# A fused state-space and local-attention block on 8 cores: LN(y) fused with its sum, epsilon on VectorE, a shifted copy on ScalarE, two loads held back, and a new order of steps with 48 warm-up products

## The chip, the cores and the metric

The kernel runs on the 8 cores of one Trainium2 chip. Each core computes two of the 16 sequences by itself, with all the weights; no core waits for another. The metric is the device time of the slowest core, in microseconds (us).

## What is computed

The input is 16 sequences of 512 tokens with 128 features, in float32. There are two residual stages, and each normalises its input and its result (LN is a layer normalisation without parameters):

```python
x = x + LN(ssd(LN(x)))        # one head, state 64, one chunk of 512 tokens
x = x + LN(ffn(LN(x)))        # two layers of attention and MLP

def ssd(x):                   # dt, B, C = split(x @ W_xproj.T); dt = softplus(dt + bias); A = -exp(A_log)
    return scan(x * dt, A * dt, B, C) + x * D
def layer(x):                 # DIM 128, 8 heads of 64, window 64
    h = shift_token(x)        # the upper 64 features come from the token before
    q, k, v = split(h @ wqkv)
    q, k = rotary_xpos(l2norm(q) * qs, l2norm(k) * ks)
    x = x + local_attention(q, k, v) @ wo      # own window and the one before
    h = LN(shift_token(x)) * lg + lb
    a, g = split(h @ w1 + b1)
    return x + (a * gelu(g)) @ w2 + b2
```

## The kernel before

A core holds its two sequences in SBUF for the whole run. z is the sequence (0 or 1), tokens lie in four blocks of 128 (m), and many steps treat a half of two blocks (h). The work is written as a list of some 960 named steps, `STEPS`. Each step belongs to one engine. The list `ORDER`, written out as numbers, says in which order the steps are issued; every engine runs through it and issues its own steps in that order, so an engine that waits for one step holds up all its later ones. `TILES` and `BANKS` give each TensorE result one of eight PSUM banks, and `free` makes TensorE wait until the bank's earlier content was read. `WARM_UPS` says how many products with zeros (128x512, bf16) TensorE runs ahead of a step, after it has its bank and before it waits for the step's operands: 7, 8, 5 and 3, together 23.

The state-space stage of a half is a chain over all engines: normalise x (`sn_stats` on VectorE, `sn_rstd` on GpSimd, `sn_apply` on VectorE), turn it (`turn_xn`, L780), project it (`ssd_tok` L788, `ssd_bc` L796), decay (`dt_abs`, `dt_log`, `decay`, `decay_tri`, `ssd_seg`, `seg_exp`), masked product (`mt`, `ssd_y`), state part (`ssd_off`, `y_off`). Then comes the normalisation of y with the residual sum, then that of the sum x1: again `sn_stats`, `sn_rstd`, `sn_apply`, with kinds "y" and "1". `sn_rstd` adds epsilon in one GpSimd instruction (L1392) and raises to the power -0.5 in a second (L1393); `ln_rstd` (L1384, L1385) does the same in the MLP and output normalisations. `sn_apply` of kind "y" scales two blocks (L1224) and adds them to the input (L1229).

The attention layers begin with `turn_x` (L681): the turned input is split into a rounded high part and a remainder for exact products. ScalarE copies the lower 64 partitions (`shift_lo`), VectorE the upper 64, one token further (L1149), and then forms both remainders (L1150, L1154). Projections are L598 to L600, scores L855, turned probabilities L862, `pv` L876, `wo` L885; `x_turn`, `turn_h`, `turn_hn`, `up` (L718 to L720) and `down` (L729) are the MLP. ScalarE copies and rounds weights (`w_hi`) and GpSimd forms their remainders (`w_lo`, L1380). ScalarE loads a function table whenever it goes between gelu and the exponentials.

SyncE issues the large loads in a fixed order: input 0, constants, input 1, rope tables (L540, 512 KB), first QKV weights (L542, 768 KB), then parameter rows, output and MLP weights, and later the copies of v between partitions. ScalarE's queue issues small rows at the start. `wx_turn` (L758 to L760) needs the projection rows, `rows` (L765, L766) needs the scale rows and b2.

## Time and profile before

| | us |
|---|---|
| two runs | 266.2 and 242.36, median 254.28 |
| the profiled execution's own time | 242.89 |
| its span, slowest core (core 1) | 241.0 |
| spans of the eight cores | 236.2 to 241.0 |
| busy: TensorE, VectorE, ScalarE, GpSimd | 216.0, 176.7, 172.9, 148.2 |

All times within the profile count from the start of the core's span. Busy times are of core 1. Two instructions of an engine may overlap in the record, so a row that groups two or more can be shorter than their sum.

### The profile page before, as it was taken

The page shows a single profiled execution, that of the slowest core. Times are in us where ns is not written, and L with a number is a line of the kernel's source. Part 1 is how long each engine was busy: PE and PEld are TensorE (multiplying, and loading weights), DVE is VectorE, ACT ScalarE, POOL GpSimd, SP SyncE. Part 2 cuts the span into 40 slices and gives each one's busy share as a digit, 9 for nine tenths or more (in the row PEclk, how much of TensorE's full clock was granted, in tenths as well). Part 3 has the DMA queues.
Part 4 walks back from the last instruction along what each step waited for, and adds up shares of the span by engine and source line. Part 5 has one row for each costly group of instructions (what it writes and reads, how often), then busy time and mean ns, then how long its engine had stood idle before and what let it go on. Part 6 is the DMA issues. An engine that isn't in the chain of part 4 may idle for free.

```text
span 241.0 us, 6122 instructions; the slowest of 8 cores (236.2 to 241.0 us)
## 1 busy us (share of the span) xinstructions
PE 216.0 (90%) x2036; PEld 175.2 (73%) x2036; DVE 176.7 (73%) x469; ACT 172.9 (72%) x538; POOL 148.2 (62%) x172
## 2 busy tenths in 40 slices
PE   5489949998999999999999999999999899979490
PEld 1368738676878887878987888789889779858270
DVE  6344899899979998689887769858667785643533
ACT  2055744486468999898989989799899799595220
POOL 1310266999776799975697796766396677150401
PEclk9999976999589999999999999999999999999997
DMA  5970004231000200000110310010200010010000
GB/s 133 286 223 2 3 1 119 55 87 27 0 3 0 62 10 22 15 11 4 44 46 0 71 42 3 16 32 0 46 4 1 3 45 4 1 42 26 22 3 22
DMA packets 7649, 9.25 MB, mean 38 GB/s; under 512 B 776, under 2 KB 5442, under 8 KB 7618
## 3 DMA queue, kind: packets, MB, share of 16 engines
q1 hardware_dynamic: 7460, 8.79, 13.8%
q8 instruction: 17, 0.28, 0.5%
q14 instruction: 14, 0.11, 0.1%
q10 hardware_dynamic: 158, 0.07, 0.1%
HBM read 4.66 MB, written 0.52 MB: 22 GB/s over the span
## 4 chain that ended last, share of the span: by engine, by line
PE 68%; DVE 12%; ACT 8%; issue 6%; DMA 3%; ACTq 1%; POOL 1%; POOLq 0%; DVEq 0%
PE shared L855 10%; PE shared L876 7%; PE shared L751 6%; PE shared L862 5%; PE shared L885 5%; PE shared L598 4%; PE shared L729 4%; PE shared L599 4%; PE shared L600 4%; DMA sq<-in_L_ffn_b_dram 3%; PE shared L847 2%; PE shared L718 2%; PE shared L720 2%; PE shared L719 2%; ACT L910 2%
## 5 line engine op out<-in xcount | busy, mean ns | idle before, releaser
L1068 ACT ACTIVATE probs<-shared,nmx 128x128 f32<-128x128 f32 x128 | 45.1, 375 | 1.9 <-PE shared L862 1.1
L1412 POOL TENSOR_TENSOR rot<-rot,rs 128x512 f32<-128x512 f32 x32 | 41.0, 1283 | 4.7 <-DVE rs L1266 4.6
L1418 POOL TENSOR_TENSOR probs<-probs,rl 128x512 f32<-128x512 f32 x32 | 33.8, 1057 | 15.1 <-DVE rl L1338 15.0
L1436 POOL TENSOR_TENSOR rot<-rot,rnorm 128x512 f32<-128x512 f32 x32 | 33.4, 1050 | 9.7 <-ACT rnorm L992 8.8
L855 PE MATMUL shared<-kT,qT 64*64 64x128 f32 x512 | 34.9, 275 | 0.0
L855 PEld LDWEIGHTS shared<-kT,qT 64*64 64x64 f32 x512 | 27.2, 132 | 9.3 <-issue 9.3
L1068 ACT ACTIVATION_READ_ACCUMULATOR probs<-shared,nmx 128x1 f32 x128 | 27.7, 216 | 0.0
L1265 DVE TENSOR_TENSOR rot<-shared,tab_c 128x512 f32<-128x512 f32 x32 | 21.8, 680 | 5.8 <-ACT sq L984 5.5
L1331 DVE TENSOR_REDUCE nmx<-shared 128x4 f32<-128x512 f32 x32 | 21.7, 681 | 4.7 <-PE shared L855 4.5
L598 PE MATMUL shared<-wqkv_hi,hT_hi 128*128 128x512 f32 x48 | 22.7, 472 | 2.1 <-issue 1.7
L984 ACT ACTIVATE sq<-shared 128x512 f32<-128x512 f32 x32 | 18.8, 599 | 5.2 <-PE shared L600 4.1
L1266 DVE TENSOR_TENSOR rs<-shared,tab_s 128x512 f32<-128x512 f32 x32 | 21.7, 678 | 0.0
L896 ACT ACTIVATE probsT<-shared 128x512 f32<-128x512 f32 x32 | 18.8, 604 | 2.8 <-PE shared L862 2.6
L751 PE MATMUL shared<-cst,rot 128*128 128x128 f32 x128 | 20.0, 287 | 0.7 <-ACT probsT L896 0.7
L1384 POOL TENSOR_SCALAR veps<-mv 128x2 f32<-128x2 f32 x12 | 2.8, 232 | 28.9 <-DVE mv L1181 28.9
L862 PE MATMUL shared<-cst,probs 128*128 128x128 f32 x128 | 19.8, 280 | 0.1
L599 PE MATMUL shared<-wqkv_lo,hT_hi 128*128 128x512 f32 x48 | 19.7, 410 | 0.0
L600 PE MATMUL shared<-wqkv_hi,hT_lo 128*128 128x512 f32 x48 | 19.5, 406 | 0.0
L1274 DVE TENSOR_REDUCE ss<-sq 128x16 f32<-128x1024 f32 x16 | 19.3, 1204 | 0.2 <-ACT sq L984 0.2
L1238 DVE SCALAR_TENSOR_TENSOR uT<-shared,pars,gates 128x256 f32<-128x256 f32 (+1 forms) x24 | 11.0, 478 | 10.3 <-ACT gates L976 10.3
L751 PEld LDWEIGHTS shared<-cst,rot 128*128 128x128 f32 x128 | 15.2, 146 | 3.1 <-issue 1.0
L885 PE MATMUL shared<-wo_s,oT 128*128 128x128 f32 x128 | 17.0, 275 | 0.4 <-ACT oT L896 0.4
(157 smaller groups left out, 559.2 us busy)
## 6 DMA issues: line engine op xcount, KB each, us to landing
v_even<-v_odd SPq DMA_DIRECT2D x28, 128.0 KB, 2.3
wqkv_s<-in_L_ffn_wqkv_dram SPq DMA_DIRECT2D x2, 768.0 KB, 7.3
w_s<-in_L_ffn_w_dram SPq DMA_DIRECT2D x2, 341.0 KB
xin<-in_L_attn_x_dram SPq DMA_DIRECT2D x2, 256.0 KB, 5.1
ropes<-const_dram SPq DMA_DIRECT2D x1, 512.0 KB, 8.0
wo_s<-in_L_ffn_wo_dram SPq DMA_DIRECT2D x2, 256.0 KB, 8.5
out_dram<-xnew SPq DMA_DIRECT2D x4, 128.0 KB, 2.0
cst<-const_dram SPq DMA_DIRECT2D x2, 192.0 KB, 4.3
```

The costliest lines, as they stand in the source:

```text
L598: mm(to, hT_hi[z][:, of], w_hi, start=True, stop=False)
L599: mm(to, hT_hi[z][:, of], w_lo, start=False, stop=False)
L600: return mm(to, hT_lo[z][:, of], w_hi, start=False, stop=True)
L751: last = turn(to[:, c * P:(c + 1) * P], rot[:, n % 2, a, c * P:(c + 1) * P], ident)
L855: last = mm(to[WIN * b:WIN * (b + 1), h * P:(h + 1) * P], qT[z][r:r + DH, h, lo:lo + WIN], keys, start=False, stop=h == 3, skip_group_chec ...
L862: last = turn(to[:, h * P:(h + 1) * P], probs[:, (n - 1) % 2, h, :], ident)
L885: last = mm(to[:, 0:D], oT[:, c, :], wo_s[:, layer, c, :], start=c == 0, stop=c == 3)
L1068: last = activation(probs[:, (n - 1) % 2, h, :], bank("scores", z, layer, arg)[:, h * P:(h + 1) * P], ACT.Exp, bias=nmx[:, (n - 1) % 2, h: ...
L1265: v.tensor_tensor(c, x, tab_c[:, layer, m, a, :].unsqueeze(1).to_broadcast([P, HEADS, DH]), ALU.mult)
L1412: g.tensor_tensor(rot[:, slot, a, :], rot[:, slot, a, :], rs[:, slot, a, :], ALU.add).then_inc(s_rope_add, 1)
L1418: g.tensor_tensor(pair, pair, rl[:, (n - 1) % 2, :].unsqueeze(2).to_broadcast([P, 4, P]), ALU.mult).then_inc(s_p_norm, 1)
L1436: g.tensor_tensor(x, x, scale, ALU.mult).then_inc(s_qk_scale, 1)
```

## The change

- `sn_apply` of kind "y" no longer subtracts the mean of y. One fused VectorE instruction per block forms y times its reciprocal deviation plus x. The sum then lies off by a number per token, which the next normalisation removes by itself; the new step `x1_shift` on GpSimd subtracts that number from x1 later, and the output sum waits for it. The statistics of y get tiles of their own for that.
- Epsilon is added by VectorE at the end of `sn_stats` and `ln_stats`, not by GpSimd.
- ScalarE makes both copies of the turned input; VectorE waits for them ahead of its two subtractions.
- SyncE waits for the four small rows before it issues the rope tables and everything behind them.
- `ORDER` is new as a whole (966 steps), and so is `BANKS`. Among the steps that move: `rows` goes from 2nd to 24th place in TensorE's list, `spread`, which reads it, from 10th to 28th in ScalarE's; `tabs` of layer 0 from 16th to 33rd in VectorE's; the first `w_hi` from 18th to 11th in ScalarE's; the second half's `turn_x` of sequence 0 from 34th to 27th in TensorE's. Near the end, `up` and `down` of sequence 1, layer 1, half 0 go ahead of the turn of the last probabilities and the last `pv`.
- Warm-ups are 48 instead of 23: 10 before `wx_turn`, 17 at ten places of the state-space stage and the first projections, 8 at six places of the last layer, 13 in the last MLP half.

```diff
-    return s + ssd_ln_steps(z, "y", h) + ssd_ln_steps(z, "1", h)
+    return s + ssd_ln_steps(z, "y", h) + ssd_ln_steps(z, "1", h) + [("x1_shift", z, 0, h)]
...
 ORDER = [
-    26, 27, 29, 16, 18, 28, 38, 17, 30, 31, 39, 32, 33, 40, 20, 44, 45, 64, 41, 65, 46, 43, 35, 47, 42, 66, 49, 48,
...
+    26, 16, 29, 27, 28, 32, 30, 33, 38, 31, 65, 17, 35, 34, 39, 40, 20, 66, 44, 41, 68, 45, 92, 46, 47, 67, 42, 93,
...
 WARM_UPS = {
-    ("wx_turn", 0, 0, 0): 7, ("turn_hn", 1, 1, 1): 8, ("up", 1, 1, (1, 0)): 5, ("down", 1, 1, 1): 3}
+    ("wx_turn", 0, 0, 0): 10, ("turn_xn", 0, 0, 1): 2, ("ssd_y", 0, 0, 0): 2, ("ssd_y", 0, 0, 1): 1,
+    ("ssd_off", 0, 0, 1): 1, ("ssd_g", 1, 0, 0): 1, ("turn_x", 0, 0, 0): 3, ("turn_x", 0, 0, 1): 2,
+    ("proj_v", 0, 0, 2): 1, ("turn_k", 0, 0, 1): 2, ("proj", 1, 0, (0, 0)): 2, ("wo", 1, 1, 0): 1,
+    ("turn_p", 1, 1, (2, 1)): 1, ("up", 1, 1, (0, 0)): 1, ("wo", 1, 1, 3): 2, ("x_turn", 1, 1, 1): 1,
+    ("turn_h", 1, 1, 1): 2, ("turn_hn", 1, 1, 1): 10, ("up", 1, 1, (1, 0)): 1, ("down", 1, 1, 1): 2}
...
+        yn_mv = [sb(f"yn_mv{z}", [P, BLK, 2]) for z in range(2)]
+        yn_r = [sb(f"yn_r{z}", [P, BLK]) for z in range(2)]
+        yn_mr = sb("yn_mr", [P, BLK])
...
+        stats_of = {kind: (sn_mv, sn_r) for kind in "x1"}
+        stats_of["y"] = (yn_mv, yn_r)
...
             load(1, 1)
+            sp.wait_ge(s_rows, N_ROWS)
             sp.dma_start(ropes[:, :, :, :, :],
                          const[:, 6 * P:].rearrange("p (c m a f) -> p c m a f", c=2, m=BLK, a=2)).then_inc(s_ropes, 16)
             sp.dma_start(wqkv_s[:, :], wqkv[0]).then_inc(s_wqkv[0], 16)
...
                         act.wait_ge(s_turn_x, count.so_far("turn_x"))
                         h = arg
-                        copy(hT_hi[z][0:D // 2, HT * h:HT * (h + 1)], bank("turn_x", z, layer, h)[0:D // 2, 0:HT]).then_inc(s_shift_lo, 1)
+                        lo, hi = HT * h + 1, min(T, HT * (h + 1) + 1)
+                        turned = bank("turn_x", z, layer, h)
+                        copy(hT_hi[z][0:D // 2, HT * h:HT * (h + 1)], turned[0:D // 2, 0:HT])
+                        copy(hT_hi[z][D // 2:D, lo:hi], turned[D // 2:D, 0:hi - lo]).then_inc(s_shift_lo, 1)
...
                         dve.wait_ge(s_turn_x, count.nth("turn_x", n))
                         lo, hi = HT * h + 1, min(T, HT * (h + 1) + 1)
                         turned = bank("turn_x", z, layer, h)
-                        link(v.tensor_copy(hT_hi[z][D // 2:D, lo:hi], turned[D // 2:D, 0:hi - lo]))
+                        dve.wait_ge(s_shift_lo, count.nth("shift_lo", n))
                         v.tensor_tensor(hT_lo[z][D // 2:D, lo:hi], turned[D // 2:D, 0:hi - lo], hT_hi[z][D // 2:D, lo:hi],
                                         ALU.subtract)
-                        dve.wait_ge(s_shift_lo, count.nth("shift_lo", n))
                         of = slice(HT * h, HT * (h + 1))
...
                             ins = v.bn_stats(stats[:, n % 2, k, :], src[:, k, :])
                         link(ins)
                         for k in range(HB):
-                            last = v.bn_aggr(mv[:, n % 2, k, :], stats[:, n % 2, k, :])
-                        last.then_inc(s_ln_stats, 1)
+                            ins = v.bn_aggr(mv[:, n % 2, k, :], stats[:, n % 2, k, :])
+                        link(ins)
+                        v.tensor_scalar(veps[:, n % 2, :], mv[:, n % 2, :, 1], LN_EPS, None, ALU.add).then_inc(s_ln_stats, 1)
...
                         if layer == "out":
                             link(last)
+                            dve.wait_ge(s_x1_shift, count.after("x1_shift", z, 0, h))
                             last = v.tensor_tensor(dst, xin[z][:, half, :], dst, ALU.add)
                         last.then_inc(s_ln_apply, 1)
...
+                        mv_of = stats_of[kind][0][z]
                         for m in HALVES[h]:
                             ins = v.bn_stats(sn_st[z][:, m, :], src[:, m, :])
                         link(ins)
                         for m in HALVES[h]:
-                            last = v.bn_aggr(sn_mv[z][:, m, :], sn_st[z][:, m, :])
-                        last.then_inc(s_sn_stats, 1)
+                            ins = v.bn_aggr(mv_of[:, m, :], sn_st[z][:, m, :])
+                        link(ins)
+                        half = slice(HALVES[h].start, HALVES[h].stop)
+                        v.tensor_scalar(sn_veps[z][:, half], mv_of[:, half, 1], LN_EPS, None,
+                                        ALU.add).then_inc(s_sn_stats, 1)
                     elif name == "sn_apply":
 
                         kind, h = arg
                         dve.wait_ge(s_sn_rstd, count.nth("sn_rstd", n))
-                        src = y[z] if kind == "y" else xin[z]
-                        dst = {"x": xn, "y": y, "1": xnew}[kind][z]
-                        for m in HALVES[h]:
-                            last = v.tensor_scalar(dst[:, m, :], src[:, m, :], sn_mv[z][:, m, 0:1],
-                                                   sn_r[z][:, m:m + 1], ALU.subtract, ALU.mult)
                         if kind == "y":
-                            link(last)
-                            half = slice(HB * h, HB * (h + 1))
-                            last = v.tensor_tensor(xin[z][:, half, :], xin[z][:, half, :], y[z][:, half, :], ALU.add)
+
+
+                            for m in HALVES[h]:
+                                last = v.scalar_tensor_tensor(xin[z][:, m, :], y[z][:, m, :], yn_r[z][:, m:m + 1],
+                                                              xin[z][:, m, :], ALU.mult, ALU.add)
+                        else:
+                            dst = {"x": xn, "1": xnew}[kind][z]
+                            for m in HALVES[h]:
+                                last = v.tensor_scalar(dst[:, m, :], xin[z][:, m, :], sn_mv[z][:, m, 0:1],
+                                                       sn_r[z][:, m:m + 1], ALU.subtract, ALU.mult)
                         last.then_inc(s_sn_apply, 1)
...
                         pool.wait_ge(s_sn_stats, count.nth("sn_stats", n))
                         of = slice(HALVES[h].start, HALVES[h].stop)
-                        link(g.tensor_scalar(sn_veps[z][:, of], sn_mv[z][:, of, 1], LN_EPS, None, ALU.add))
-                        g.tensor_tensor(sn_r[z][:, of], sn_veps[z][:, of], minus_half[:, of],
+                        g.tensor_tensor(stats_of[kind][1][z][:, of], sn_veps[z][:, of], minus_half[:, of],
                                         ALU.pow).then_inc(s_sn_rstd, 1)
+                    elif name == "x1_shift":
+
+                        h = arg
+                        half = slice(HB * h, HB * (h + 1))
+                        pool.wait_ge(s_sn_apply, count.after("sn_apply", z, 0, ("1", h)))
+                        link(g.tensor_tensor(yn_mr[:, half], yn_mv[z][:, half, 0], yn_r[z][:, half], ALU.mult))
+                        g.tensor_tensor(xin[z][:, half, :], xin[z][:, half, :],
+                                        yn_mr[:, half].unsqueeze(2).to_broadcast([P, HB, D]),
+                                        ALU.subtract).then_inc(s_x1_shift, 1)
```

## Rows read from the trace of the kernel before

**Rows 1.** Busy us (instructions) by stretch, granted clock, DMA share and GB/s, core 1

```profile
30.00:66.00 36.00, 30.39 (x211) 23.56 (x212) 34.48 (x85) 20.07 (x63) 29.45 (x34) 0.83 0.19 48
33.00:42.00 9.00, 6.84 (x24) 5.47 (x25) 8.69 (x26) 3.65 (x10) 5.89 (x12) 0.62 0.26 75
60.00:69.00 9.00, 8.46 (x59) 7.34 (x60) 7.55 (x16) 4.99 (x19) 5.71 (x7) 0.62 0.00 1
72.00:205.00 133.00, 132.00 (x1457) 111.52 (x1452) 104.86 (x242) 121.59 (x384) 100.53 (x103) 1.00 0.09 22
```

**Rows 2.** Timeline of core 1, first 13 us: start, duration, engine, line, tiles

```profile
0.98 3.17 PE L605 MATMUL shared<-zeros_h 128*128 128x512 bf16 x7 [0.98 <-DVE zeros_h L1348]
...
6.06 0.60 DVE L1224 TENSOR_SCALAR xn<-xin,sn_mv,sn_r 128x128 f32<-128x128 f32 x2 [0.57 <-POOL sn_r L1393]
...
7.79 0.56 PE L760 MATMUL shared<-sq,ones 1*128 1x3 f32 x2
...
10.55 1.22 PE L765 MATMUL shared<-sq,ones 1*128 1x256 f32 x2 [2.19 <-DMA sq<-in_L_ffn_b_dram]
...
12.55 0.69 PE L780 MATMUL shared<-cst,xn 128*128 128x128 f32 x2
```

**Rows 3.** Timeline of core 0, TensorE, 5 to 13 us

```profile
core 0 of [0, 1, 2, 3, 4, 5, 6, 7], span 236.2 us
...
9.40 0.69 PE L780 MATMUL shared<-cst,xn 128*128 128x128 f32 x2
```

**Rows 4.** Busy time by stretch as in rows 1, core 3

```profile
12.00:24.00 12.00, 11.28 (x42) 8.78 (x42) 5.44 (x23) 6.53 (x25) 1.88 (x5) 0.50 0.40 120
```

**Rows 5.** Timeline of core 1, two calls of line L788

```profile
13.80 1.09 PE L788 MATMUL shared<-wx_tok,y 128*128 128x65 f32 x4 [0.56 <-ACT y L896]
...
26.05 0.66 PE L788 MATMUL shared<-wx_tok,y 128*128 128x65 f32 x4
```

**Rows 6.** Timeline of core 1, normalisation of y and x1, first half

```profile
29.45 0.42 DVE L1229 TENSOR_TENSOR xin<-xin,y 128x256 f32<-128x256 f32 x1
...
31.74 1.26 POOL L1380 TENSOR_TENSOR wqkv_lo<-wqkv_s,wqkv_hi 128x512 fp32r<-128x512 f32 x1
31.81 1.53 DVE L1224 TENSOR_SCALAR xnew<-xin,sn_mv,sn_r 128x128 f32<-128x128 f32 x2
```

**Rows 7.** Lines by themselves, core 1: duration in ns, least/median/most

```profile
L1323 DVE SCALAR_TENSOR_TENSOR y<-shared,et,y x6: 333/341/343, 26.5 to 70.2; 128x128 f32<-128x128 f32 x6
...
L1392 POOL TENSOR_SCALAR sn_veps<-sn_mv x12: 209/217/223, 5.0 to 76.4; 128x2 f32<-128x2 f32 x12
...
L1149 DVE CAST hT_hi<-shared x8: 426/428/430, 34.4 to 172.8; 64x256 fp32r<-64x256 f32 x4, 64x255 fp32r<-64x255 f32 x4
...
L896 ACT ACTIVATE hT_hi<-shared x8: 363/377/402, 34.2 to 172.4; 64x256 fp32r<-64x256 f32 x8
```

**Rows 8.** Timeline of core 1, 196 to 198 us, GpSimd beside VectorE

```profile
196.75 1.04 POOL L1418 TENSOR_TENSOR probs<-probs,rl 128x512 f32<-128x512 f32 x1
196.78 1.28 DVE L1199 TENSOR_TENSOR xnew<-xin,xnew 128x256 f32<-128x256 f32 x1
```

**Rows 9.** Everything that touches the QKV weights' tile, core 1

```profile
L896 ACT ACTIVATE wqkv_hi<-wqkv_s x6: 622/626/632, 23.8 to 99.4; 128x512 fp32r<-128x512 f32 x6
...
DMA to landing us min/median/max: 4.7/7.3/9.8
```

**Rows 10.** Timeline of core 1, the tail from 220 us

```profile
220.18 0.60 ACT L896 ACTIVATE oT<-shared 128x512 f32<-128x512 f32 x1 [0.62 <-PE shared L876]
...
221.65 1.06 PE L885 MATMUL shared<-wo_s,oT 128*128 128x128 f32 x8
...
222.95 0.48 DVE L1178 BATCH_NORM_STATS2 stats<-xres 128x6 f32<-128x128 f32 x2
...
223.74 0.43 DVE L1165 COPY hM<-shared 64x255 f32<-64x255 f32 x1
...
229.07 1.25 PE L605 MATMUL shared<-zeros_h 128*128 128x512 bf16 x5 [1.11 <-ACT hnT_hi L965]
```

4 lines of the change are left out of this document (2 added, 2 removed), and 100 rows, old and new, of tables (BANKS, ORDER).

## Prediction, made before the changed kernel was run

> **What bounds the kernel now.** I read the stages first (busy time of each engine by stretch) [rows 1]. From 72 to 205 us TensorE is busy for 132.0 of 133 us at the full granted clock, 2.4 GHz. Nothing in the change takes a product out of that stretch, so it is a block that can be moved but hardly shrunk. What can be won lies in front of it and behind it. From 30 to 66 us it is VectorE that is full, 34.48 of 36 us, while TensorE's mean granted clock is 0.83. The clock is lost in two dips, 33 to 42 us and 60 to 69 us, each with a mean of 0.62, and part of each ran at 1.2 GHz.
>
> Then the timeline of the first 13 us [rows 2]. TensorE ends the turn of the projection weights (L760) at 8.35 us. The next step in its list is `rows` (L765), and it stands until 10.55 us, when the row of b2 has landed. It then needs 2 us itself, so the first turn of the input (L780) starts at 12.55 us, though its operand was written by 6.66 us. Core 0 had its rows sooner: there the same turn starts at 9.40 us and the whole span is 236.2 us [rows 3]. It is 3.15 us earlier at the start and 4.8 us shorter at the end. So time won at the start gets through to the end.
>
> Last the clock in the start stage. Core 3's window from 12 to 24 us shows a granted clock of 0.50 with TensorE busy for 11.28 us [rows 4]. Core 1's record has no change of clock there, but its instructions tell the same: four products of L788 take 1.09 us at 13.80 and 0.66 us at 26.05 [rows 5].
>
> **The change, part by part**, against the profiled execution's own 242.9 us (span 241.0 and 1.9 around it). That is the lower of the two runs shown (242.36), not their median of 254.28, which is the mean of that run and one of 266.2. The forecast is for executions like the profiled one.
>
> *Order of the start, and the held loads.* `rows` goes from 2nd to 24th in TensorE's list, and the first turn follows the weights at once: 12.55 - 8.35 = 4.2 us. The held loads (rope tables, first QKV weights) now wait on SyncE for the four small rows; behind that wait are the remaining parameter rows, the output and MLP weights and every `v_shift`. They leave the DMA engines to input, constants and rows, so the weight turn may start a little before 7.3 us. The ten warm-ups in front of it take, at seven in 3.17 us, 0.45 us each and end at 5.5 us [rows 2], so at most 1.8 us. Against it: `ready` now stands behind the statistics of the second input, at most 1.2 us. I take 4.4, with ends 3.0 and 6.0.
>
> The first reader of the QKV weights today starts at 23.8 us, and that load took 9.8 us when it shared the engines and 4.7 us when it did not [rows 9]. Issued at about 7.3 instead of 3.3 us it lands between 12.0 and 17.1 us. Its reader moves from 18th to 11th in ScalarE's list and would be reached at about 15 us. What is queued behind it there are the C copy and the first `seg_exp`, for which the first masked product waits. I take nothing, and up to 2.1 us as the upper end.
>
> *Clock.* Three warm-ups more at the start and 17 spread over the front keep TensorE occupied where it waits. If the start ran at 2.4 GHz, half of 11.28 us would be saved, 5.6 us, were TensorE alone there; but ScalarE, VectorE and GpSimd stand between its steps. I take 2.0, ends 0 and 5.6. The first dip costs 6.84 x 0.38 = 2.6 us of TensorE, but in a stretch that VectorE fills, so I take nothing. The second costs 8.46 x 0.38 = 3.2 us and lies at the edge of the full stretch: I take 1.5, ends 0 and 3.2 [rows 1].
>
> *Normalisation of y.* For each half two scalings and an addition become two fused instructions. The fused form's nearest rows are 0.34 us each [rows 7], like the scalings, so the addition goes: 0.42 us and its gap, 0.45 [rows 6]. The later scaling of x1 (L1224) took 1.53 us for two beside the weight subtraction on GpSimd (31.74) [rows 6], where two take 0.60 undisturbed [rows 2]. In the new order the second weight subtraction stands in front of the reciprocal root of x1 instead, under VectorE's work, so 0.93 comes off. Together 1.4; at the other end the reciprocal root waits for that 1.26 us subtraction and the gain is 0.1.
>
> The epsilon on GpSimd is 0.22 us a time, 12 times here [rows 7] and as often in the MLP stages. VectorE gets a tiny instruction of its own with a link in front, which no row shows in this form; between 0.1 and 0.25 us by its neighbours. On the chain it is an exchange, taken as 0, ends -0.1 and +0.1 for each of the four or so that are exposed. The shifted copy takes 0.43 us eight times from VectorE and gives 0.38 us to ScalarE [rows 7]. But VectorE's two subtractions now wait for both copies: from the turned input to the last subtraction it was 3 x 0.43 = 1.3 us on VectorE and is 2 x 0.38 + 2 x 0.43 = 1.6. Behind that wait on VectorE stands the next `dt_abs` and the second scaling of x1, and the first projection waits for it: 0.3 lost once, up to 0.3 eight times. In the front VectorE is the full one, but it also gets five of the epsilons and the rope tables, which move from 16th to 33rd place in its list. I let these cancel. The new step on GpSimd (`x1_shift`, four times) handles 256 elements per partition, and 512 take 1.04 us [rows 8]; it is placed long before its reader, the output sum, so it is hidden. Without that cover it would be 4 us at most.
>
> Does fusing also free y's step from GpSimd? Rows 8 speak against: an addition with both inputs in SBUF took 1.28 us while GpSimd worked on the probabilities for 1.04 us. The Trainium skill says the same in "GPSIMD Engine Reference", Key points: the SBUF interfaces are shared, with contention for VectorE instructions in a two-port mode or with two SBUF inputs. The fused instruction has two SBUF inputs, so by that rule it can still be stretched where it meets GpSimd; by the row it would lose up to 0.86 us a time. Today's scaling is stretched in the same place, so the sum counts neither; had all four halves met GpSimd only in the new form, 4 x 0.86 = 3.4 us would come on top, 236.2.
>
> *Tail.* The products of `down` no longer stand between the last `pv` and `wo`: the output copy was there at 220.78, `wo` began at 221.65, so 0.8. The output statistics of the first half (222.95) no longer stand ahead of the copy `x_hi` (223.74) on VectorE, so 0.8. The warm-ups before `up` fall from five, which take 1.25 us, to one; the subtraction that `up` needs hides half of the 1.0 us: 0.5 [rows 10]. Together 2.1, ends 1 and 3.5.
>
> *Price of the warm-ups.* At 2.4 GHz one costs 1.25 / 5 = 0.25 us [rows 10] where TensorE would have had work. Seventeen in the front make 4.3 at most; most stand where it waits. I take 1.0.
>
> Sum: 4.4 + 2.0 + 1.5 + 1.4 + 2.1 - 0.3 - 1.0 = 10.1, and 242.9 - 10.1 = **232.8 us**.
>
> **Rivals.**
> - *VectorE eats the rest.* The front is full on VectorE whatever the clock, so only the start and the tail come through: 242.9 - 4.4 - 2.1 + 0.3 + 1.0 = 237.7 us. For it: 34.48 of 36 us. Against: VectorE idles much of the first 24 us, and that idle time shrinks when its feeders come sooner.
> - *The clock holds all the way.* 3.6 more in the start stage and 1.7 at the second dip: 232.8 - 5.3 = 227.5 us. For it: both dips follow waits of TensorE, which is where the warm-ups stand.
> - *The weights come late.* ScalarE stands for 2.1 us at its first weight copy: 234.9 us. For it: the load is issued 4 us later and read earlier. Against: nothing but the small rows is left ahead of it.
> - *The full stretch gets holes (slower).* Two sequences, two layers and four blocks make 16 times the chain scores, exponentials, normalisation, turn, `pv`. If the new order leaves 1 us of that chain uncovered each time, TensorE waits 16 us more: 248.8 us. It decides from 0.94 us each, where the time passes 247.8, 2% above. Against: TensorE waits only 1 us in 133 today, and the smallest distance in its list from a block of scores to the turn of its probabilities grows from 6 to 10 steps.
>
> **How the numbers follow.** Forecast 0.52, clock holds 0.12, late weights 0.10, VectorE eats the rest 0.19, holes 0.07. The measurement can tell about 2% from no change, so faster means below 238.0 us. The first three lie there, and half of the fourth, as it lies at 237.7: 0.83 faster; the other half, 0.10, the same; 0.07 slower. The range reaches from below the clock case to past the VectorE case, since its start term alone may be 1.4 smaller: 225.5 to 239.5.
>
> **What would show it.** The first turn (L780) starts near 8 us, not 12.55. L788 takes 0.66 us for four from the start if the clock term is right. The 60 to 69 us window shows no 0.5 clock. TensorE's full stretch begins 7 to 9 us earlier and is as long as before. The tail from the last `pv` to the end is about 2 us shorter than 22. It would be wrong if ScalarE waits for the QKV weights, if TensorE's idle time between 65 and 195 us is well above 1 us, or if VectorE has no more idle time in the front and still ends late.

## The result: slower by 2%

| | before | after |
|---|---|---|
| median, measured together on one chip | 243.01 us | 249.78 us |
| ratio, 95% interval | | 1.0206 [1.0152, 1.0259] |
| profiled execution, own time | 242.89 us | 248.04 us |
| span of the slowest core, all cores | 241.0 (236.2 to 241.0) | 246.3 (242.3 to 246.3) |

The forecast was 232.8 us and faster. Some executions run some per cent longer with the cores of a die at a lower clock; the ratios here and below leave them out, while medians in us count every run, and without them the changed kernel's median is 248.0 us. The page of the changed kernel, slowest core (core 5): span, busy times, and the granted clock by slices.

```profile
span 246.3 us, 6181 instructions; the slowest of 8 cores (242.3 to 246.3 us)
...
PE 224.9 (91%) x2061; PEld 174.5 (71%) x2061; DVE 178.9 (73%) x481; ACT 177.1 (72%) x546; POOL 145.2 (59%) x156
...
PEclk9775579999979999999999999999999999999998
```

TensorE is busy for 9 us more than before, and the clock is low in slices 2 to 6 (6 to 37 us). The changed kernel's cores differ in just that. The view of the cores:

```profile
core 2: 242.6 us, clock 0.976
core 3: 242.8 us, clock 0.976
...
core 5: 246.3 us, clock 0.949
```

Busy time by stretch with the columns of [rows 1], core 5 of the changed kernel, then core 3:

```profile
12.00:24.00 12.00, 10.79 (x47) 7.76 (x45) 4.71 (x21) 6.51 (x22) 2.19 (x6) 0.64 0.53 153
24.00:36.00 12.00, 12.00 (x44) 7.86 (x44) 8.46 (x37) 3.46 (x11) 6.12 (x7) 0.61 0.04 5
30.00:66.00 36.00, 31.19 (x218) 21.54 (x216) 31.73 (x75) 22.33 (x71) 23.90 (x25) 0.95 0.18 48
60.00:69.00 9.00, 6.79 (x67) 4.55 (x64) 8.85 (x18) 4.95 (x22) 6.39 (x7) 0.91 0.11 24
72.00:205.00 133.00, 131.28 (x1408) 108.59 (x1406) 104.56 (x244) 120.77 (x378) 100.67 (x101) 1.00 0.09 22
```

```profile
12.00:24.00 12.00, 10.82 (x65) 7.66 (x64) 8.12 (x31) 7.57 (x26) 4.98 (x8) 0.97 0.48 126
24.00:36.00 12.00, 10.35 (x51) 6.81 (x50) 11.01 (x36) 4.84 (x15) 5.74 (x7) 1.00 0.22 68
```

Core 3 gets 65 products done between 12 and 24 us, core 5 gets 47. The time of equal products tells the same: four products of L814 take 0.68 us at 15.52 on core 3 and 1.15 us at 16.19 on core 5.

```profile
15.52 0.68 PE L814 MATMUL shared<-CT,BT 64*128 64x128 f32 x4 [0.34 <-ACT CT L907]
```

This measure also works where a record shows a plain 1.00, as core 1's does in the start of the kernel before, over the products of [rows 5]. By it all eight cores of before ran their start at 1.2 GHz, up to 19.7 to 23.3 us. In the changed kernel four cores (2, 3, 4, 6) leave half clock for good at 12.5 to 12.7 us. The other four are at it up to 31.2 to 32.7 us, and they end last.

Yet the warm core too ends at 242.8, above every core of before. So there is a second loss. To find it I cut the span at two steps that both kernels have, the first and the last turn of `x_turn`. The line by itself shows their starts; first the kernel before (core 1), then the changed one (core 5):

```profile
L690 PE MATMUL shared<-cst,xres x16: 270/272/300, 84.3 to 223.3; 128*128 128x128 f32 x16
```

```profile
L701 PE MATMUL shared<-cst,xres x16: 270/273/329, 86.7 to 229.3; 128*128 128x128 f32 x16
```

The front is 2.4 us longer, the full stretch 142.6 us instead of 139.0, and the tail 17.0 instead of 17.7: +2.4 + 3.6 - 0.7 = 5.3, the whole difference of the two spans. The cut is not quite the same work on both sides: in the new order a projection and the turn of the parameter rows come behind the first `x_turn`, and a turn of k ahead of it. By the busy times of their lines that puts 0.7 us into the full stretch instead of the front, in every kernel below that has the new order there (e11 lacks the parameter rows, e15 has the old place). This cut, taken on all eight cores of each profiled execution, is the measure of everything below:

| medians over 8 cores, us | front: to the first `x_turn` | full stretch: first to last | tail: to the end | span |
|---|---|---|---|---|
| before | 82.8 (79.5 to 84.3) | 139.0 | 17.7 | 239.5 |
| after | 84.7 (81.9 to 86.7) | 142.6 | 17.0 | 245.0 |
| e1_old_warmups | 88.4 | 142.6 | 19.0 | 250.0 |
| e3_code_only | 83.5 | 142.0 | 17.8 | 243.3 |
| e4_rows_later | 80.2 | 139.0 | 17.8 | 237.5 |
| e5_order_only | 85.0 | 143.4 | 17.1 | 245.9 |
| e7_copies_only | 83.1 | 140.9 (139.4 to 140.9) | 17.8 | 241.3 |
| e8_fused_only | 80.8 | 139.4 | 19.3 (17.7 to 19.3) | 238.7 |
| e9_eps_only | 83.8 | 139.7 | 19.3 (17.8 to 19.3) | 242.1 |
| e10_new_front | 82.6 | 139.0 | 17.8 | 239.7 |
| e11_new_rest | 88.7 | 145.5 | 17.6 | 251.7 |
| e12_rows_fused | 78.1 | 139.4 | 17.7 | 235.2 |
| e15_late_rest | 81.9 | 147.5 | 19.1 | 248.5 |
| e17_more_filled | 74.7 | 139.4 | 17.7 | 231.9 |

The time of a run is that of the slowest core, so it lies above the median span by what the worst core draws.

**Where the won start went.** The timeline of the changed kernel's core 5:

```profile
7.58 0.41 PE L791 MATMUL shared<-cst,xn 128*128 128x128 f32 x2 [0.46 <-DVE xn L1249]
...
15.01 0.63 ACT L907 ACTIVATE wqkv_hi<-wqkv_s 128x512 fp32r<-128x512 f32 x1 [0.62 <-DMA wqkv_s<-in_L_ffn_wqkv_dram]
15.66 0.38 ACT L907 ACTIVATE CT<-shared 64x256 f32<-64x256 f32 x1
...
16.19 1.15 PE L814 MATMUL shared<-CT,BT 64*128 64x128 f32 x4 [1.07 <-ACT CT L907]
...
29.07 2.02 PE L807 MATMUL shared<-y,wx_bc 128*128 128x256 f32 x4
30.88 0.63 PE L616 MATMUL shared<-zeros_h 128*128 128x512 bf16 x1
31.44 1.22 PE L814 MATMUL shared<-CT,BT 64*128 64x128 f32 x4
32.59 1.16 PE L616 MATMUL shared<-zeros_h 128*128 128x512 bf16 x3
33.59 0.38 PE L692 MATMUL shared<-cst,xnew 128*128 128x128 f32 x2
```

The first turn starts at 7.58 instead of 12.55 us [rows 2]: the 5 us are won. The first `turn_x` (L692) starts at 33.59, within 0.1 us of before (33.49). Between them, from 12 to 36 us, TensorE is busy for 22.79 of 24 us, most of it at 1.2 GHz. It also has steps of the second sequence in front of `turn_x` (L807 takes 2.02 us, L814 1.22). On core 3, mostly at 2.4 GHz, the same `turn_x` starts at 27.43, 6.1 us earlier than before.

After that comes the stretch in which VectorE is full, and there core 3 loses its lead as well: `turn_x` of sequence 1 starts at 61.50 on it, at 66.10 on core 5 and at 60.54 before. The timeline of VectorE on core 5, with GpSimd beside it:

```profile
62.85 1.81 POOL L1401 TENSOR_TENSOR w_lo<-w_s,w_hi 128x768 fp32r<-128x768 f32 x1
62.88 3.08 DVE L1249 TENSOR_SCALAR xnew<-xin,sn_mv,sn_r 128x128 f32<-128x128 f32 x2
64.61 1.27 POOL L1440 TENSOR_TENSOR rot<-rot,rs 128x512 f32<-128x512 f32 x1
...
66.10 0.41 PE L692 MATMUL shared<-cst,xnew 128*128 128x128 f32 x2 [2.21 <-DVE xnew L1249]
```

Two scalings take 3.08 us where they take 0.60 alone [rows 2]; two GpSimd steps run beside them from start to end, and TensorE waits 2.21 us for their result. Before, this pair took 1.54 us beside one such step.

### The profile page after: what moved, and what is told of

Same layout as the page of the kernel before. It is cut to its first block, busy times and chain, and to the rows that moved or that the text cites. A ratio compares the mean times of both kernels' runs of the same rounds, so it can differ in the third digit from the quotient of the medians.

```text
span 246.3 us, 6181 instructions; the slowest of 8 cores (242.3 to 246.3 us)
## 1 busy us (share of the span) xinstructions
PE 224.9 (91%) x2061; PEld 174.5 (71%) x2061; DVE 178.9 (73%) x481; ACT 177.1 (72%) x546; POOL 145.2 (59%) x156
## 4 chain that ended last, share of the span: by engine, by line
PE 50%; DVE 16%; issue 13%; ACT 8%; POOL 5%; DMA 5%; ACTq 1%; POOLq 0%; DVEq 0%; SPq 0%
PE shared L866 7%; PE shared L887 5%; PE shared L896 4%; PE shared L762 4%; PE shared L873 4%; ACT probs L1082 3%; DMA wqkv_s<-in_L_ffn_wqkv_dram 3%; PE shared L609 3%; PE shared L611 3%; PE shared L610 3%; DVE ss L1295 2%; PE shared L740 2%; DVE nmx L1352 2%; PE shared L616 2%; PE shared L858 2%
## 5 line engine op out<-in xcount | busy, mean ns | idle before, releaser
L1446 POOL TENSOR_TENSOR probs<-probs,rl 128x512 f32<-128x512 f32 x32 | 33.2, 1041 | 25.4 <-DVE rl L1359 25.3
L1082 ACT ACTIVATION_READ_ACCUMULATOR probs<-shared,nmx 128x1 f32 x128 | 27.2, 213 | 0.0
L616 PE MATMUL shared<-zeros_h 128*128 128x512 bf16 x48 | 17.8, 477 | 3.6 <-ACT hnT_hi L979 2.2
L1295 DVE TENSOR_REDUCE ss<-sq 128x16 f32<-128x1024 f32 x16 | 19.3, 1207 | 1.7 <-ACT sq L998 1.7
L1405 POOL TENSOR_TENSOR rstd<-veps,minus_half 128x2 f32<-128x2 f32 x12 | 8.4, 702 | 19.8 <-DVE veps L1196 19.6
L762 PE MATMUL shared<-cst,rot 128*128 128x128 f32 x128 | 19.4, 277 | 0.6 <-POOL rot L1464 0.4
L610 PE MATMUL shared<-wqkv_lo,hT_hi 128*128 128x512 f32 x48 | 19.2, 400 | 0.0
L611 PE MATMUL shared<-wqkv_hi,hT_lo 128*128 128x512 f32 x48 | 19.2, 400 | 0.0
L896 PE MATMUL shared<-wo_s,oT 128*128 128x128 f32 x128 | 17.5, 280 | 0.5 <-ACT oT L907 0.4
```

Source lines behind the costliest of these rows:

```text
L610: mm(to, hT_hi[z][:, of], w_lo, start=False, stop=False)
L611: return mm(to, hT_lo[z][:, of], w_hi, start=False, stop=True)
L762: last = turn(to[:, c * P:(c + 1) * P], rot[:, n % 2, a, c * P:(c + 1) * P], ident)
L896: last = mm(to[:, 0:D], oT[:, c, :], wo_s[:, layer, c, :], start=c == 0, stop=c == 3)
L1082: last = activation(probs[:, (n - 1) % 2, h, :], bank("scores", z, layer, arg)[:, h * P:(h + 1) * P], ACT.Exp, bias=nmx[:, (n - 1) % 2, h: ...
L1446: g.tensor_tensor(pair, pair, rl[:, (n - 1) % 2, :].unsqueeze(2).to_broadcast([P, 4, P]), ALU.mult).then_inc(s_p_norm, 1)
```

## The experiments

The kernel before was run with each call on the same chip. Ratios are against it. The theories: (A) the new warm-ups stand in the way; (B) they are needed; (C) the order of the later stages costs; (D) the code changes cost.

**e1_old_warmups**: the changed kernel with the old table.

```diff
-    ("wx_turn", 0, 0, 0): 10, ("turn_xn", 0, 0, 1): 2, ("ssd_y", 0, 0, 0): 2, ...   (48)
+    ("wx_turn", 0, 0, 0): 7, ("turn_hn", 1, 1, 1): 8, ("up", 1, 1, (1, 0)): 5, ("down", 1, 1, 1): 3
```

> The changed kernel with one thing undone: the warm-up table is the old one (7, 8, 5 and 3, none in the front). Theory A (the clock is the loss: in the changed kernel TensorE runs at 1.2 GHz from 17 to 33 us, and the 17 warm-ups of the front do not lift the clock but stand in TensorE's way at 0.43 us each): 3 to 5 us faster than the changed kernel, so about 1.00 to 1.01 of before; window 12 to 36 us still at 0.5 for most of it. Theory B (the warm-ups do help and without them it would be worse): slower than the changed kernel, 1.03 to 1.04 of before. Theory C (the order of the later stages loses the time): no difference, 1.02.

255.07 us, ratio 1.0517 [1.0464, 1.0571]. A falls: without them it is 3% worse still. Its core 1 by stretch (columns of [rows 1]):

```profile
24.00:36.00 12.00, 11.51 (x36) 8.13 (x37) 9.27 (x39) 3.49 (x11) 6.00 (x7) 0.50 0.07 10
36.00:48.00 12.00, 11.45 (x43) 8.54 (x42) 7.97 (x16) 5.86 (x16) 4.52 (x6) 0.77 0.30 91
48.00:60.00 12.00, 9.74 (x59) 6.94 (x61) 10.72 (x20) 7.86 (x23) 9.88 (x9) 0.72 0.10 23
```

Half clock lasts to beyond 36 us. The front grows from 84.7 to 88.4, the tail from 17.0 to 19.0, and the full stretch stays at 142.6. So the warm-ups are worth 3.7 us in the front and 2.0 in the tail; with the old table the new order's tail is 1.3 us longer than before's, not shorter. In the full stretch they cost nothing, because they stand where TensorE would wait. Without them the waits can be seen:

```profile
206.73 1.13 PE L892 MATMUL shared<-wo_s,oT 128*128 128x128 f32 x8 [0.59 <-ACT oT L903]
...
223.57 0.36 PE L725 MATMUL shared<-hnT_hi,w_hi 128*128 128x256 f32 x1 [1.69 <-DVE hnT_lo L1168]
...
231.35 1.13 PE L892 MATMUL shared<-wo_s,oT 128*128 128x128 f32 x8 [0.79 <-ACT oT L903]
```

These are waits for operands that ScalarE and VectorE deliver. Between the two `x_turn` steps TensorE is idle for 5.4 us here and for 3.2 us in the kernel before.

**e4_rows_later**: the kernel before with one step moved.

```diff
 TensorE's order: wx_turn, -rows-, turn_xn, ssd_tok, turn_xn, ssd_bc, ssd_tok, +rows+, ...
```

> The kernel before with a single step moved: the step that spreads b2 and the scales goes from 2nd to 7th place in TensorE's list, behind the second token projection of sequence 0, so that nothing waits for the small rows ahead of the first turns. If time won at the start gets through, as core 0 of the profile suggested: 3 to 4 us faster, 0.985. If TensorE's clock or VectorE takes it back, as happened to the 5 us lead of the changed kernel by 34 us: 0 to 1 us, 0.995 to 1.00.

240.94 us, ratio 0.9904 [0.987, 0.9939]. The front is 2.6 us shorter and nothing behind it changes (139.0, 17.8). The time wins less than the 3 to 4 us of the first forecast and more than the 0 to 1 of the second.

**e3_code_only**: all code of the change except the hold, in the old order, banks and warm-ups.

```diff
 old ORDER, with ("x1_shift", z, 0, h) put in behind each ("resid_bias", z, 0, h)
```

> The code changes alone (LN of y fused with its sum, epsilon on VectorE, both copies of the turned input on ScalarE, the new GpSimd step placed behind the bias addition of the same half) in the old order, old banks, old warm-ups, loads not held. Theory A or C (the loss comes from the new order and its warm-ups): 0.99 to 1.00 of before. Rival D (the code changes lose it: fused instruction stretched by GpSimd, 20 more VectorE instructions, ScalarE's second copy ahead of the projections): 1.01 to 1.02.

247.67 us, ratio 1.0219 [1.0186, 1.0251]. D holds in the old order. Half of the 3.0 us by which the full stretch grows is a fall of the clock at 210 to 216 us (mean 0.72) on seven cores; core 6, without it, has 140.5.

**e5_order_only**: new order, banks and warm-ups with the code of before.

```diff
 new ORDER without x1_shift; new BANKS; new WARM_UPS; all functions of before
```

> The new order, banks and warm-ups with the code of before (old normalisation of y, epsilon on GpSimd, copy on VectorE, loads not held). Theory A or C (order and warm-ups lose the time): 1.02 to 1.04 of before. Rival D (the code changes lose it): 1.00 to 1.01. If the held loads are what costs: about 1.01, with the first weight copy on ScalarE no longer waiting near 15 us.

253.3 us, ratio 1.0433 [1.0373, 1.0494]. C holds too, with slightly more than it forecast: full stretch 143.4 us. The two losses don't add, since 1.0219 and 1.0433 would make more than the changed kernel's 1.0206. Why the new order takes less time with the new code than with the old stays open; the median spans of the two profiled executions lie only 0.9 us apart.

The code came apart next, in the old order.

**e8_fused_only**

```diff
-  y = (y - mean) * r ; xin = xin + y
+  xin = y * yn_r + xin          # and x1_shift on GpSimd later; epsilon and copies as before
```

> The kernel before with LN(y) fused with its sum (four scalar_tensor_tensor in place of four scale steps and two sums), its own statistics tiles, and GpSimd's x1_shift behind each sequence's LN(1), which the last normalisation waits for; epsilon and the copies as before. Theory F (the subtraction on GpSimd, about 2 us each beside VectorE's work, delays VectorE and GpSimd's own later steps by more than the fusion saves): 244 to 246 us, with turn_x of sequence 1 (59.8 us before) no earlier than before. Theory P (the fusion pays as the prediction had it, 0.1 to 1.4 us): 241 to 242.3 us, with turn_x of sequence 0 about 1 us earlier than 32.8 us and later steps keeping the lead.

243.58 us, ratio 1.0015 [0.997, 1.006], between the two theories. The front is 2.0 us shorter, the full stretch 0.4 longer, the tail 1.6 longer. The tail's steps are the same. On the six cores where it is 19.3 us the granted clock falls once more within it than on the others, where it is 17.7.

**e7_copies_only**

```diff
-  ACT: copy lo            DVE: copy hi; subtract hi; (wait) subtract lo
+  ACT: copy lo; copy hi   DVE: (wait) subtract hi; subtract lo
```

> The kernel before with one part of the change: both copies into hT_hi are ScalarE's, one after the other, and VectorE only subtracts. All parts of the code together cost 2.2% in the old order (about 5 us). Theory S (this copy is the dear part: TensorE's projections wait for hT_hi and hT_lo behind turn_x, and two copies in a row on ScalarE end about 0.6 us later than two copies side by side, eight times, most of them covered): 244 to 246 us, with longer waits of the projections in 33 to 66 us. Theory V (VectorE was the bound in 36 to 66 us and is relieved of 0.6 us per step there): 241 to 242 us. Theory N (covered, and bought elsewhere): within 0.3% of before.

246.82 us, ratio 1.0128 [1.0029, 1.0228]. Theory S. VectorE's waits between 30 and 70 us show it; before, VectorE waited for ScalarE's copy nowhere in that stretch:

```profile
DVE hT_lo L1153 <- ACT hT_hi L896: 2.5, 2, 2.0
```

The medians of front and full stretch grow by 0.3 and 1.9 us; 1.5 of the latter is again a fall of the clock, as cores without it have 139.4.

**e9_eps_only**

```diff
-  POOL: veps = var + eps; rstd = veps ** -0.5
+  DVE: ... bn_aggr; veps = var + eps          POOL: rstd = veps ** -0.5
```

> The kernel before with epsilon added by VectorE behind bn_aggr instead of by GpSimd ahead of its power, in all LayerNorms. The prediction took this at 0: one short VectorE instruction more and one GpSimd instruction less in the same chain. Theory E (GpSimd's step was the dearer one): 241 to 242.4 us, with less wait of turn_h's and turn_x's readers for the normalisation. Theory X (VectorE is behind in the tail of each layer, so the extra instruction and its link delay hn): 243 to 245 us, with the waits of TensorE for hn longer than the 1.2 us of before.

246.49 us, ratio 1.0132 [1.0056, 1.0208], above both theories. The front grows by 1.0, the full stretch by 0.7, the tail by 1.6. The tail is again a fall of the clock, on five cores; the other three have 17.8. Timeline of its core 1, the instruction that was taken at nothing:

```profile
55.97 1.28 POOL L1414 TENSOR_TENSOR rot<-rot,rs 128x512 f32<-128x512 f32 x1
56.32 0.25 DVE L1216 BATCH_NORM_AGGREGATE sn_mv<-sn_st 128x2 f32<-128x6 f32 x2
56.61 0.68 DVE L1219 TENSOR_SCALAR sn_veps<-sn_mv 128x2 f32<-128x2 f32 x1
57.20 1.21 DVE L1278 TENSOR_REDUCE ss<-sq 128x16 f32<-128x1024 f32 x1
...
61.55 0.66 PE L681 MATMUL shared<-cst,xnew 128*128 128x128 f32 x2 [1.62 <-DVE xnew L1228]
```

The same place of the kernel before:

```profile
56.05 0.25 DVE L1215 BATCH_NORM_AGGREGATE sn_mv<-sn_st 128x2 f32<-128x6 f32 x2
56.21 1.19 DVE L1274 TENSOR_REDUCE ss<-sq 128x16 f32<-128x1024 f32 x1
...
60.54 0.41 PE L681 MATMUL shared<-cst,xnew 128*128 128x128 f32 x2 [0.88 <-DVE xnew L1224]
```

Two numbers per partition take 0.68 us beside GpSimd's addition (0.17 elsewhere), on a VectorE that is full. `ss` moves from 56.21 to 57.20 and `turn_x` from 60.54 to 61.55. Of this 1.0 us the statistics ahead of the instruction were already 0.27 late, so 0.7 is its own.

**e2_no_hold**: the changed kernel without SyncE's wait.

```diff
-            sp.wait_ge(s_rows, N_ROWS)
```

> The changed kernel without SyncE's wait for the four row loads, so that rope tables and wqkv are issued at once, as before the change. Theory H (wqkv is late in the new order: it landed at 15.0 us and ScalarE's rounding copy of it held its later copies up, VectorE idle for 2.2 us): 1 to 2 us faster than the changed kernel's 249.8 us, so 247.5 to 249. Theory L (the first rows of x are then late again, since all loads share the 16 DMA engines): first turn_xn goes from 7.3 us back towards 9 to 12 us and the time is 250 to 253 us.

Two of its five runs can be compared, 249.96 and 250.31 us, too few for an interval. They lie a little above the changed kernel's (247.75 to 249.78), against Theory H. Theory L's reason is absent as well: the first turn starts at 7.4 us on core 1 of both. From issue to landing the weights took 10.9 us without the hold and 7.9 with it. The hold neither gives nor takes anything that these runs can tell.

Then the order came apart, with the code of before.

**e10_new_front** and **e11_new_rest**

```diff
 e10: new ORDER, BANKS, WARM_UPS up to turn_x(0,0,1); the old ones behind it
 e11: the old ones up to turn_x(0,0,1); new ORDER, BANKS, WARM_UPS behind it
```

> The code of the kernel before; its steps up to turn_x(0,0,1) in the changed order with the changed front's banks and warm-ups, everything behind in the order of before (banks moved where the seam needs it), warm-ups of before at the end. Theory R (the loss of the new order, 4.3% with the old code, sits in its later part): 239 to 241.5 us, the start's 3 to 4 us kept. Theory Q (it sits in the front, where TensorE runs 17 to 33 us at half clock and the first sequence's lead is lost): 245 to 250 us.

> The counterpart: the code and the front of the kernel before up to turn_x(0,0,1), and behind it the changed order with its banks and its warm-ups. Theory R: 247 to 252 us, with the loss growing between 72 and 220 us, where TensorE has no idle time to give. Theory Q: 241 to 244 us.

244.88 us, 1.0097 [1.0075, 1.012], and 255.44 us, 1.0527 [1.0494, 1.056]. The new front alone wins nothing, against Theory R's forecast of 239 to 241.5: its median front is as before (82.6), and one core ran 27 us at half clock and ended at 243.0. The loss sits in the later order, as R had it. In e11, where 17 banks had to be chosen anew at the seam, it is 5.9 us of front and 6.5 of full stretch.

**e15_late_rest**: the old order up to `turn_hn`(0,0,0), 93 us, the new one behind it; warm-ups of before.

> Code, warm-ups and order of before up to turn_hn(0,0,0), at 93 us, and the order and banks of the changed kernel only behind it. The counterpart with the new order from 33 us on took 1.053. Theory M (most of the loss sits in 36 to 93 us, where the new order leaves TensorE waiting for VectorE): 244 to 246.5 us. Theory T (it sits behind, where TensorE is the bound): 248 us or more.

252.73 us, 1.0389 [1.032, 1.0459]. Theory T: most of the loss is behind 93 us, where TensorE is the bound. The full stretch takes 147.5 us, 8.5 more than before. TensorE's timeline of core 1 shows two of its waits, 2.2 us of it:

```profile
102.27 0.39 PE L717 MATMUL shared<-hnT_hi,w_hi 128*128 128x256 f32 x1 [0.76 <-DVE rs L1265]
106.70 1.60 PE L728 MATMUL shared<-w_s,uT 128*128 128x128 f32 x12 [1.41 <-ACT probs L1067]
```

These are waits for a bank that another engine has not yet read. Part belongs to the seam: 19 of 271 banks had to be chosen anew there, so 1.0389 may well be above what the new order costs in the changed kernel.

**e6_front_warmups**: the changed kernel with the new warm-ups in the front and the old three entries at the end.

> The changed kernel with its warm-up table cut behind the front: the entries up to proj(1,0) stay, the eight late ones give way to the three of the kernel before (8 before turn_hn, 5 before up, 3 before down). Theory W (the ten late products between 190 and 230 us fill gaps and keep the clock, so they cost nothing): 249.5 to 251.5 us, with the granted clock falling once more at 200 to 235 us. Theory O (they push real products back: from 72 us on the changed kernel spends 8.4 us on warm-up products where the one before spends 4.7): 247 to 248.5 us.

252.03 us, ratio 1.0402 [1.0348, 1.0457], from two runs. The tail is 18.4 us instead of 17.0, so the late warm-ups fill gaps, they don't make them. Theory O falls.

**e16_after_fused**: the changed kernel with copies and epsilon as before, fusion kept.

> The changed kernel with the shifted copy back on VectorE and epsilon back on GpSimd; fusion, order, banks, warm-ups and the held loads stay. In the old order these two parts cost 1.3% each. Theory I (they are dear anywhere): 245 to 247.5 us, 1 to 2% below the changed kernel. Theory J (the new order was laid out around their durations, so taking them out costs): 251 to 254 us.

251.87 us, 1.0339 [1.025, 1.0427], again two runs. The full stretch is 142.8 us as in the changed kernel. In the new order these two parts cost nothing there. The time is the one that Theory J forecast, but the full stretch shows nothing of its reason. Four cores had 24 to 27 us at half clock; three of them took 248.4 to 249.7 us and the fourth 245.3, and the other four 242.5 to 243.5. Whether the two parts gain anything in the new order stays open.

**Towards a faster kernel.** e12 is the kernel before with `rows` later and LN(y) fused. e13 adds warm-ups ahead of `wx_turn`, e14 also in the gaps at 28 to 32 us, e17 also at the first `ssd_tok`.

```diff
 e12: rows behind ssd_tok(0,0,1); xin = y * yn_r + xin; x1_shift
-    ("wx_turn", 0, 0, 0): 7,
+    ("wx_turn", 0, 0, 0): 12,                                            # e13
+    ("turn_x", 0, 0, 0): 5, ("proj", 0, 0, (0, 0)): 6,                   # e14
+    ("wx_turn", 0, 0, 0): 13, ("ssd_tok", 0, 0, 0): 2,                   # e17
```

> A version meant to be faster than both: the kernel before with the rows step behind ssd_tok (which alone gave 0.990) and LN(y) fused with its sum (which alone gave 1.0015, but led by 1.5 to 1.9 us from 72 to 217 us before it lost this in the last 20 us). If the gains add and last: 239 us, ratio 0.985. If the end eats the second gain again, by a fall of the granted clock near 226 us that both showed on some cores: 240.5 to 241.5 us, ratio 0.99.

241.94 us, 0.9959 [0.9926, 0.9993], less than either forecast. Seven cores ended at 233.8 to 235.9 us and core 5 at 239.8. From 6 to 30 us, core 1 and then core 5 (columns of [rows 1]):

```profile
6.00:30.00 24.00, 21.12 (x99) 16.43 (x99) 15.65 (x68) 12.79 (x44) 7.56 (x16) 1.00 0.43 126
```

```profile
6.00:30.00 24.00, 22.84 (x87) 17.62 (x87) 13.13 (x58) 11.07 (x38) 4.93 (x12) 0.57 0.43 126
```

Core 1's record shows no change of clock, but its products do. The same step, core 1 and then core 5:

```profile
19.00 0.96 PE L793 MATMUL shared<-wx_tok,y 128*128 128x65 f32 x4
```

```profile
24.55 1.11 PE L793 MATMUL shared<-wx_tok,y 128*128 128x65 f32 x4
```

At 2.4 GHz four such products take 0.66 us. So all eight cores start at half clock, seven up to 18.2 to 20.1 us and core 5 up to 26.6. One core in eight draws the longer stretch, and the metric is that core.

> The kernel before with rows later and LN(y) fused (0.996, where seven cores took 234 to 236 us and one, at half clock from 7.7 to 28.2 us, 239.8), and 12 instead of 7 warm-ups ahead of wx_turn, which fill the 2.4 us in which TensorE stood idle before its first turn. Theory G (this gap lets the clock fall): no core at half clock before 28 us, all cores at 234 to 237 us, and 238 to 239.5 us in all, ratio 0.98. Theory K (it falls on some core in any case, or the five products push the first turn back by 1 us): 240.5 to 242 us.

240.96 us, 0.9906 [0.9849, 0.9964], Theory K. All cores still fell for a time, seven of them for about 10 us or less, and all were out of it by 19.4 us.

> The same with five more warm-ups before turn_x(0,0,0) and six before the first projection, in the gaps of 1.4 and 1.9 us at 28 to 32 us, behind which the clock was granted at 0.50 for 6.8 us. Theory G: this fall is gone, the first projections run at 0.22 us in place of 0.43 us, and the time is 1 to 2 us below that of the version with the start filled alone. Theory V (VectorE is the bound from 36 to 66 us and eats what TensorE wins there): the fall is gone and the time is the same within 0.5 us.

240.39 us, 0.9864 [0.98, 0.9927]. The fall at 30 to 37 us is gone on all cores, and e13 and e14 can't be told apart in time: Theory V.

> The fastest version so far (0.986), whose eight cores still drew 3 to 10 us at half clock from about 9 us on, with a 13th warm-up ahead of wx_turn and two before the first ssd_tok, in the 0.7 and 0.6 us in which TensorE still waited there. Theory G (these gaps let the clock fall): fewer cores fall, and 237.5 to 239 us, ratio 0.98. Theory K (the fall comes however the gaps are filled, only its place changes from core to core): 239.5 to 241 us, ratio as before.

**238.02 us, 0.9827 [0.9744, 0.9909]**: the fastest, by the two ratios 3.7% below the changed kernel. From 8 us on core 0 shows no product at half speed in the start, and the others are through with 3 to 7 us of half clock by 17.5 us. Seven cores end at 231.4 to 233.9, one at 235.8. Cores 1 and 3 of this execution run the same list 0.1 us apart until the tail: their last turn of `x_turn` starts at 214.7 and 214.6. The view of the cores:

```profile
core 1: 233.9 us, clock 0.981
...
core 3: 232.3 us, clock 0.985
```

The stretch of 214 to 226 us, core 1, then core 3:

```profile
214.00:226.00 12.00, 8.57 (x42) 5.77 (x40) 5.19 (x19) 2.83 (x6) 2.54 (x5) 0.86 0.04 11
```

```profile
214.00:226.00 12.00, 8.22 (x50) 5.34 (x50) 5.62 (x19) 2.83 (x6) 2.54 (x5) 1.00 0.04 11
```

One fall of the clock on core 1: 233.9 - 214.7 = 19.2 us of tail, against 17.7 on core 3. It costs 1.5 us, and nothing in the two cores' steps or start times tells which of them it will strike.

**e18_after_filled**: the same idea in the changed kernel.

```diff
-    ("wx_turn", 0, 0, 0): 10, ("turn_xn", 0, 0, 1): 2,
+    ("wx_turn", 0, 0, 0): 12, ("turn_xn", 0, 0, 0): 1, ("turn_xn", 0, 0, 1): 4, ("ssd_g", 0, 0, 0): 3,
```

> The changed kernel with seven more warm-ups in the gaps of its start (two more ahead of wx_turn, one and two more before the first two turn_xn, three before the first ssd_g, where TensorE waited 1.0, 0.5, 0.7 and 1.1 us). In the profiled execution three cores ran at half clock for 24 us from 8 us on and the slowest took 246.3 us, while three warm ones took 242.3 to 242.8. Theory G: no core falls for more than 7 us and the time is 2 to 3.5 us below the changed kernel's, ratio 1.007 to 1.013. Theory K: the same as the changed kernel, 1.02.

247.12 us, 1.0174 [1.0126, 1.0221], with eight more warm-ups. The median front went from 84.7 to 82.4, but two cores still ran at half clock for 14 and 17 us, and the full stretch stays at 142.6. The intervals of the two kernels overlap; Theory G fell short of its forecast.

## Why the prediction was wrong

Two steps failed. The full stretch, taken as unchanged, grew by 3.6 us. And the start's gain, which came, did not get through: four cores lost it to a longer half clock, the others to a full VectorE.

- *Start, 4.4.* Right at its own place: the first turn came 5.0 us earlier between the two profiled cores, and 4.3 in the medians of eight (7.3 instead of 11.6 us). What failed is that it gets through to the end. e4 gets 2.6 us through to the first `x_turn` from `rows` alone. In the changed kernel the gain was spent by the next steps: the median front is 1.9 us longer than before, and even the warmest core's is only 2.4 us shorter than core 1's before.
- *Start clock, 2.0.* It came true on four cores and turned round on the other four. Before, all eight ran at 1.2 GHz up to 19.7 to 23.3 us. After, cores 2, 3, 4 and 6 left it at 12.5 to 12.7 us and ended at 242.3 to 244.5; cores 0, 1, 5 and 7 stayed in it up to 31.2 to 32.7 and ended at 245.5 to 246.3. The term's low end, 0, assumed that the clock gets no worse. The forecast took the clock as a state of a kernel, where it is a draw of each core, and the metric takes the worst of eight. Even the warm cores did not keep the gain: 6.1 us ahead at the first `turn_x`, core 3 was 1.0 us behind at that of sequence 1.
- *Second dip, 1.5.* The clock did recover: 0.91 and 1.00 in 60 to 69 us instead of 0.62 [rows 1]. It didn't pay, because there TensorE waited 2.21 us for the stretched scalings. VectorE's busy time in 30 to 66 us is 31.73 and on core 3 33.96 of 36 us. That is the condition of the rival "VectorE eats the rest", and with the lost lead of core 3 it is what happened in the front.
- *Normalisation of y, 1.4.* Right in size: e8's front is 2.0 us shorter. The first scaling pair of x1 came down from 1.53 to 0.60 us as forecast, while that of sequence 1, which the forecast left out, went from 1.54 to 3.08. Part of it is given back, by the full stretch (0.4) and by a fall of the clock in the tail.
- *Epsilon, 0.* The size was off. The exchange on the chain holds in the tail: from the statistics to `hn` it is 1.9 us in both kernels. But on a full VectorE beside GpSimd the instruction took 0.68, not 0.1 to 0.25 us, and e9 costs 1.3%, of which 1.6 us are the fall of the clock in the tail.
- *Shifted copy, -0.3.* The upper end, 0.3 us eight times, was nearer: e7 costs 1.3%, with a wait of up to 2.0 us, part of it through the clock.
- *Held loads, 0.* Nothing speaks against it: e2 shows no difference that its two runs could tell. The first QKV weights landed at 15.0 us, where it was reached, and the C copy behind it held the masked product for 1.07 us.
- *Price of the warm-ups, 1.0.* Wrong in sign: by e1 they are worth 3.7 us of front and 2.0 of tail, and in the full stretch they stand in waits.
- *Tail, 2.1.* From the output copy of the last `pv` to the end it was 20.8 us before [rows 10] and is 19.4 now (226.90 to 246.3): 1.4. It needs the new warm-ups: with the old ones (e1) the part behind the last `x_turn` is 19.0 us, against 17.7 before. The wait ahead of `wo` shrank as forecast, in the two rows of core 5:

```profile
226.90 0.60 ACT L907 ACTIVATE oT<-shared 128x512 f32<-128x512 f32 x1 [2.40 <-PE shared L887]
...
227.64 1.13 PE L896 MATMUL shared<-wo_s,oT 128*128 128x128 f32 x8 [0.25 <-ACT oT L907]
```

- *The full stretch, 0.* This step failed most: "a block that can be moved but hardly shrunk" was read as one that hardly grows either. It grew by 3.6 us, 0.7 of it moved work. That is the slower rival, "the full stretch gets holes", with a chance of 0.07: a new order there with the old code costs 4.4 (e5), 6.5 (e11) and 8.5 us (e15) of full stretch. Its size was smaller (not 16 us), and not the 16 chains of scores and probabilities were uncovered but a few waits for `wo` and `up`. The time still came out near its 248.8, at 248.04 us in the profiled execution, since nothing of the front's gains was left to set against it. The argument used against it, one distance in TensorE's list, looked at TensorE's own order and not at when the other engines deliver operands and read banks.

Where the 3.6 us lie can be counted between the two `x_turn` steps. TensorE is busy for 139.0 us there and was for 135.8; it is idle for 3.6 and was for 3.2. Of the 3.2 us more of busy time 2.1 are six warm-ups. They are no work: without them, in e1, the stretch is as long and the 2.1 us are waits. The moved steps make 0.7. The remaining 0.8 us (0.3 idle, 0.5 busy) are not shown one by one. The window of 72 to 205 us (131.28 of 133 us, against 132.00) gives no hint, as the warm-ups stand behind it, from 202 us on.

## To carry to other kernels

When an order of steps is replaced as a whole, cut both timelines at steps they share and ask for each piece how long it takes; "busy" doesn't show whether a full stretch got longer, and products with zeros count as busy. Check that the same steps lie between the cuts. Change one thing where the profile names the waiting step: `rows` moved alone, the fused sum, and warm-ups in the named gaps gave 0.983, while the new order with all parts gave 1.021. On eight cores the one that draws the longest half clock in the start sets the time: in the changed kernel such cores had a front of 86.0 to 86.7 us, the others 81.9 to 83.5. Read the clock of a start from the time of equal products too: a record that shows 1.00 throughout can lie over products at half speed.

## What the runs showed of the hardware

- At the start all eight cores of the kernel before ran at 1.2 GHz (four products of L788 in 0.90 to 1.09 us, later 0.66) up to 19.7 to 23.3 us, also the five whose record shows 1.00 from 0 to 24 us. Core 1's 128x512 warm-ups take 0.45 us in the same record, against 0.25 in the tail.
- A fall of TensorE's clock strikes single cores of one execution, with the same instructions and start times within 0.1 us, and costs 1.5 us in the tail (19.2 and 19.3 instead of 17.7) or in the full stretch (140.9 instead of 139.4).
- At the start it costs more: front 81.1 us on e12's core 5, median 78.1.
- A short VectorE instruction is stretched by GpSimd as a long one is: 128x2 took 0.68 instead of 0.17 us, a pair of 128x128 scalings 1.54 and 3.08 instead of 0.60. The Trainium skill's "GPSIMD Engine Reference", Key points, puts such contention down to the SBUF interfaces that both engines share, for VectorE instructions in a two-port mode or with two SBUF inputs. These rows agree that the engines hinder each other; which of the two cases they are no row shows. The pair of 3.08 us shows that the delay goes on over two GpSimd instructions in a row.
